# One-hot comparisons against numbers in PSUM, other places for routing, gathers and sums, and products of zeros in four attention steps

## The diff under test

Five things change.

- The place numbers 1 to 20, which a one-hot comparison is made against, are copied once, in step 8, into free columns of PSUM bank 6. The six one-hots in attention steps 24 to 32 read them there; all others read the SBUF constant as before. TensorE's turn of the maxima, which writes bank 6, waits in those steps for the one-hot.
- The first part's routing pieces, which stood in steps 19, 20, 21 and 22, stand in 19, 20, 22 and 23. The counting that ends them comes after the scores of step 24 on TensorE, and after the maximum on VectorE.
- In steps 28, 29, 31 and 32 TensorE multiplies zeros (384 columns into bank 7) between the output product and the scores.
- In the expert tiles the two gathers of a tile stand after chunks 1 and 3, not 2 and 3.
- The sum of experts stands before the gating of chunk 3, not after it; at the end the last tile's down product stands before a turn and a sum.

```diff
+        place_numbers = ps[:, 6, 3 * P:3 * P + CAP]
+        NUMBERS = 8
+        HOT = {24: 0, 26: 1, 28: 2, 30: 3, 31: 4, 32: 5}
...
         def gathered_beside(i, c):
-            if CHUNKS - GATHERS.get(i, 0) <= c:
-                return PARTS[1][0] + sum(GATHERS.get(k, 0) for k in range(i)) + c - (CHUNKS - GATHERS[i])
+            if c % 2 == 1 and i in GATHERS:
+                return PARTS[1][0] + sum(GATHERS.get(k, 0) for k in range(i)) + c // 2
...
-            def one_hot(n):
+            def one_hot(n, numbers=cv["place"]):
+                dve.wait_ge(s_nums, 1)
...
-                                cv["place"].unsqueeze(1).unsqueeze(1).to_broadcast(wide_units), ALU.is_equal
+                                numbers.unsqueeze(1).unsqueeze(1).to_broadcast(wide_units), ALU.is_equal
...
-                if t == 24:
-                    route(0, 5)
...
                 if t < STEPS:
                     maximum(t)
+                if t == 24:
+                    route(0, 5)
...
+                if t == NUMBERS:
+                    v.tensor_copy(place_numbers, cv["place"]).then_inc(s_nums, 1)
...
-                if t in (19, 20, 21, 22):
-                    route(0, t - 19)
-                if t == 22:
-                    route(0, 4)
+                for k in {19: (0,), 20: (1,), 22: (2, 3), 23: (4,)}.get(t, ()):
+                    route(0, k)
...
-                if t in (24, 26, 28, 30, 31, 32):
-                    one_hot({24: 0, 26: 1, 28: 2, 30: 3, 31: 4, 32: 5}[t])
+                if t in HOT:
+                    one_hot(HOT[t], place_numbers)
...
+                    if c == 3 and i - 1 in SUMS and SUMS[i - 1] % 4 == 2:
+                        add_experts(SUMS[i - 1] // 4)
                     gate_part(i, c)
                     if c == 0:
                         last_low_part(i - 1)
-                    if c == 3 and i - 1 in SUMS and SUMS[i - 1] % 4 == 2:
-                        add_experts(SUMS[i - 1] // 4)
...
+            def warm_late(t):
+                pe.wait_ge(s_v, MACROS)
+                pe.wait_ge(s_ht, 5 if t < STEPS - 2 else 6)
+                mm(ps[:, 7, 0:3 * P], zeros[:, 0:P], zeros[:, P:4 * P], start=True, stop=True)
...
                 pe.wait_ge(s_m2, t + 1)
                 used(pe, s_mtc, t)
+                if t == NUMBERS:
+                    pe.wait_ge(s_nums, 1)
+                if t in HOT:
+                    pe.wait_ge(s_oh, HOT[t] + 1)
...
                 if r == 0:
-                    pe.wait_ge(s_on, 21)
+                    pe.wait_ge(s_on, 22)
...
                 if i == 0 and c == 1:
                     pe.wait_ge(s_mtc, STEPS)
+                    pe.wait_ge(s_oh, len(HOT))
...
-                if t == 24:
-                    count_chosen(0)
...
+                if t in (STEPS - 4, STEPS - 3, STEPS - 1, STEPS):
+                    warm_late(t)
                 if t < STEPS + 2:
                     scores(t)
+                if t == 24:
+                    count_chosen(0)
...
             turn_rows(BESIDE)
+            down(NT - 1)
             turn_rows(BESIDE + 1)
             add_up(BESIDE - 1)
-            down(NT - 1)
```

More of the change, by code:

```diff
@@ L230, in build @@
         s_fill = sem("warm_operand_ready")
+        s_nums = sem("place_numbers_ready")
         s_zero = sem("diagonals_cleared")
```

## The computation

```python
x = x + attention(layernorm(x), ctx, ctx)      # 16 heads of 8, softmax over 64 keys
x = x + moe(layernorm(x))

def moe(h):                                    # 4 groups of tokens as 64 sequences here
    probs = softmax(h @ gate_w.T)              # 8 experts
    chosen = top_k(probs, 2)
    place = running_count(chosen)              # in its expert, kept up to a capacity
    dispatch = one_hot(place)                  # token -> (expert, slot)
    rows = einsum(dispatch, h)                 # the gather
    out = (silu(rows @ w1) * (rows @ w3)) @ w2
    return einsum(out, dispatch * probs)
```

## Baseline

| | before |
|---|---|
| time, median of 3 runs | 442.92 us (442.44 to 459.47) |
| the profiled execution | 442.71 us |
| its span in the trace | 440.6 us |
| TensorE busy | 397.9 us (90%), 4212 matmuls |
| VectorE busy | 257.4 us (58%) |
| ScalarE busy | 229.3 us (52%) |
| GpSimd busy | 222.3 us (50%) |
| mean granted TensorE clock | 0.905 |

### One profiled run, no edit

The page is one execution under the profiler, slowest core; times in us unless marked ns, Lnnn a source line. Parts: engine busy times, 40 slices in busy tenths (PEclk is TensorE's granted clock), DMA queues, the critical chain, the costliest instruction groups (busy, mean ns, idle before and its releaser), DMA issues.

```text
span 440.6 us, 10899 instructions
## 1 busy us (share of the span) xinstructions
PE 397.9 (90%) x4212; PEld 328.4 (75%) x4212; DVE 257.4 (58%) x585; ACT 229.3 (52%) x449; POOL 222.3 (50%) x353
## 2 busy tenths in 40 slices
PE   6899899998898999769787899999998989999886
PEld 2578787877687888658565777778996867899775
DVE  6657757669677443443665675756654553565443
ACT  3475657557364431323567455665845554564521
POOL 3658587696927080021863353456665463453310
PEclk9999999999699555556999899999999998999999
DMA  8562541615412312000033333000033333004602
GB/s 234 162 217 40 193 160 65 223 24 203 129 72 58 142 50 85 1 1 0 0 132 132 132 131 132 0 0 3 2 137 126 131 132 132 2 0 150 210 24 73
DMA packets 14401, 42.32 MB, mean 96 GB/s; under 512 B 912, under 2 KB 9616, under 8 KB 11792
## 3 DMA queue, kind: packets, MB, share of 16 engines
q1 hardware_dynamic: 14352, 41.64, 27.8%
HBM read 28.01 MB, written 13.63 MB: 95 GB/s over the span
## 4 chain that ended last, share of the span: by engine, by line
PE 44%; issue 3%; DVE 3%; POOL 1%; DVEq 0%
PE ps L1318 7%; PE ps L1319 7%; PE ps L1320 7%; PE ps L1458 4%; PE ps L1397 4%; PE ps L1400 3%; PE ps L1435 3%; PE ps L1398 3%; PE ps L1414 2%; PE ps L1306 2%; PE ps L1404 1%; PE ps L1405 1%; DVE gated L1009 1%; POOL h_ring L535 0%; DVE slots L986 0%
## 5 line engine op out<-in xcount | busy, mean ns | idle before, releaser
L582 POOL TENSOR_TENSOR gated_lo<-gated,gated_hi 128x240 fp32r<-128x240 f32 (+1 forms) x144 | 94.9, 684 | 108.9 <-ACT gated_hi L706 108.7
L1009 DVE TENSOR_TENSOR gated<-ps,silu 128x480 f32<-128x480 f32 (+1 forms) x96 | 57.7, 602 | 56.2 <-PE ps L1320 22.7
L715 ACT ACTIVATE silu<-ps 128x480 f32<-128x480 f32 (+1 forms) x72 | 37.9, 526 | 70.0 <-PE ps L1320 68.5
L1318 PE MATMUL ps<-slots,w_parts 128*128 128x480 f32 (+1 forms) x168 | 66.4, 395 | 2.6 <-DVE gated L1009 1.6
L644 ACT ACTIVATE probs_t<-ps 128x1024 f32<-128x1024 f32 x32 | 32.8, 1024 | 64.4 <-PE ps L1205 64.4
L1319 PE MATMUL ps<-slots,w_parts 128*128 128x480 f32 (+1 forms) x168 | 61.9, 368 | 0.0
L1320 PE MATMUL ps<-slots,w_parts 128*128 128x480 f32 (+1 forms) x168 | 61.7, 367 | 0.0
L851 DVE TENSOR_REDUCE row_max<-ps 128x16 f32<-128x1024 f32 x32 | 39.2, 1224 | 37.0 <-PE ps L1196 37.0
L1201 PE MATMUL ps<-qx,kx 32*128 32x128 f32 x512 | 58.3, 344 | 0.5 <-issue 0.5
L706 ACT CAST gated_hi<-gated 128x480 fp32r<-128x480 f32 (+1 forms) x96 | 52.4, 546 | 5.4 <-DVE gated L1009 3.7
L1196 PE MATMUL ps<-kx,qx 32*128 32x128 f32 x512 | 50.3, 326 | 2.6 <-issue 1.5
(11 more groups left out here) (119 smaller groups left out, 831.8 us busy)
## 6 DMA issues: line engine op xcount, KB each, us to landing
w_parts<-w_kept SPq DMA_DIRECT2D x12, 1408.0 KB, 6.0
w_kept<-w_parts SPq DMA_DIRECT2D x8, 1408.0 KB, 9.0
w_raw<-in_weights SPq DMA_DIRECT2D x8, 704.0 KB, 5.1
x_all<-in_x SPq DMA_DIRECT2D x8, 256.0 KB, 5.8
ctx_ring<-in_ctx_t SPq DMA_DIRECT2D x8, 256.0 KB, 6.1
out<-x_all SPq DMA_DIRECT2D x8, 256.0 KB, 3.5
aug_raw<-in_aug SPq DMA_DIRECT2D x1, 256.0 KB, 5.0
late_sb<-in_late SPq DMA_DIRECT2D x1, 146.0 KB, 4.1
```

The source lines that it names most:

```text
L582: ins = g.tensor_tensor(gated_lo[i % 2][:, c, cols], gated[:, q % RING, cols], gated_hi[i % 2][:, c, cols].bitcast(F32), ALU.subtract)
L715: s.activation(silu[:, c % 2, 0:n], ps[:, c % 2, 0:n], ACT.Silu).then_inc(s_si, 1)
L1009: v.tensor_tensor(gated[rows, q % RING, 0:n], ps[rows, bank, 0:n], silu[rows, c % 2, 0:n], ALU.mult).then_inc(s_gt, 1)
L1318: mm(to, w_parts[:, slot, 1, cols], hi, start=True, stop=False)
```

## Forecast, written ahead of the run

The prediction took TensorE to set the pace in the attention's second half, at half clock until 206. It summed 442.9 - 14 (that stretch) - 4 (routing) - 1 (gathers and sums) = 424 us, between 414 and 439.

## On the chip

| | before | after |
|---|---|---|
| time, median | 442.68 us of 4 runs (442.19 to 459.47) | 419.12 us of 4 runs (417.24 to 425.83) |
| the profiled execution, and its span | 442.71, 440.6 us | 425.83, 424.0 us |
| TensorE busy | 397.9 us (90%) | 391.3 us (92%) |
| VectorE busy | 257.4 us (58%) | 257.7 us (61%) |
| mean granted TensorE clock, profiled | 0.905 | 0.932 |

What follows compares the result with a forecast made beforehand.

Steps and rivals of the forecast that it cites:

- 18 us into the attention: Attention terms of the sum: 14 us from its second half, 4 us from moving the routing out of step 21.
- The moved gathers and sums I put at 1 us: Expert tiles: the new places of the gathers and sums were to save 1 us.
- the 3.54 us one-hot: Attention step 26: VectorE's comparison, stretched from about 0.48 us beside GpSimd on SBUF, held back the slot copy behind it.
- the idle 1.11 us: Attention step 26: TensorE idle before the next scores, then at half clock until 206; PSUM numbers were to remove the idle.
- If the clock then holds: Attention's second half: 54.19 us of TensorE work shrinks to 31.7; a third to a half returns as waits, saving 12 to 15.
- TensorE idles near the end of the attention: Steps 30 to 34: TensorE busy only 7.32 us of 12; such idle times may drop the clock again, zeros fill some.
- Routing, 3 to 4 us: Attention step 21: moving the routing out shortens the earlier clock drop, 8.00 us at mean clock 0.57, by 3 to 4 us.
- The strongest way to slower, 451 us: Attention: the clock falls anyway, zeros and new waits only lengthen the chain, giving 451 us; slower by over 2%: chance 0.05.
- six new waits of the maxima's turn for the one-hots: Attention, in the slower case: TensorE's turn of the maxima waits for the one-hots six times, about 0.5 us each.
- The zeros, put at 1.3 us each at half clock: Attention, in the slower case: the four products of zeros lengthen the chain by about 1.3 us each, by estimate.

## Review

### Why the prediction was right in its sum and wrong in its split

The forecast was 424 us, between 414 and 439, and faster; measured were 419.12 us, 23.6 us less. That this came out is partly luck: the sum put 18 us into the attention and 1 us into the expert tiles, and the runs show about 9 and 14.5, two errors of opposite sign.

**The main cause.** The change gains most in the expert tiles, 14.5 of the 23.6 us in the profiles, by the places of two things that are small in the diff. First, VectorE's sum of experts now stands ahead of the gating of chunk 3. Before, TensorE waited for it three times, 6.0 us in all, since it stood behind a gating that waits for TensorE's own newest products; behind two of the waits the granted clock was at half for about 3.4 us each. From the copy of tile 12's result to the end the time fell from 111.2 to 101.8 us. With this one place undone in the changed kernel the time rose from 419.12 to 433.36 us, ratio to before 0.9723 (0.9622 to 0.9824) instead of 0.9457, the three waits were back, and the last stretch took 112.2 us. Second, gathers after chunks 1 and 3 instead of 2 and 3 leave time to copy the slots out between them: a wait of 2.15 us ahead of a gather went, from the copy of tile 1 to that of tile 2 it took 9.9 us instead of 13.0, and to that of tile 12 90.2 us instead of 95.3. With the sum of experts alone put back it stayed at 90.2, so this is the gathers'. The last tile's down product, moved ahead of a turn and a sum, is worth little: from the copy of tile 22 to that of tile 23 it took 4.22 us instead of 4.69. With gathers, sums and the last product as before and only the attention changed, the kernel took 436.54 us (0.9806); with these three alone 429.97 us (0.9632).

**"The moved gathers and sums I put at 1 us": the step that failed.** It was off by 13.5 us. The prediction stayed where the clock was lowest for longest and did not ask of the moved operations who waits for them. The waits of TensorE over the expert tiles had it: 2.12, 2.12 and 1.82 us ahead of the sums, without a named releaser, and 2.15 us ahead of a gather.

**The clock in the attention.** The prediction took the 3.54 us one-hot for the cause of the idle 1.11 us, and that for the cause of the half clock. The first half is shown: with the numbers in SBUF the one-hot took 3.31 us again and TensorE idled for 0.88 us, with PSUM 0.47 us and no such wait. The second is not: with the long one-hot and the idle time, but the routing moved, the clock stayed at 1.00 for another 15 us and fell three steps later, as in the changed kernel. In the kernel before, and in that with only the places in the expert tiles changed, it fell after an idle 1.1 us there. What beside the idle time decides it is open.

The Trainium skill ("SBUF — State Buffer", section "Who interferes with whom") says that a VectorE instruction with two SBUF inputs contends with a GpSimd instruction that reads SBUF. The traces agree: 3.54, 3.53 and 3.31 us beside GpSimd's weight splitting with both operands in SBUF, and 0.47 us beside the same run of it with one in PSUM. The three long ones each ended 0.35 us after the GpSimd operations that followed the weight splitting (1.40 us, splitting h), which fits a wait for both.

**"If the clock then holds", 12 to 15 us.** This is the term of the attention that came out too large. The clock held for 10 us more, until about 152, and was then at half for 51 us, where before it was at half for 64 us from 142 on. Two gathers, which write the banks of the scores, waited for VectorE's maximum of those scores, 1.16 and 0.97 us at full clock where it had been 0.96 and 0.59 us at half; half clock began behind the second. That TensorE idles near the end of the attention was said, and so was that this may drop the clock again; the price was not drawn from it. In the profiles, little or nothing was gained from step 27 to tile 1 (89.8 us before; 93.9 after, where the clock fell a second time at 216; 86.1 to 89.9 us in the variants). The attention's gain that the profiles before and after show lies between steps 20 and 27: 6.5 us. For the unprofiled runs, which had a higher clock, 23.6 us less 14.5 leaves 9.1 us by estimate; the kernel with the attention alone changed gives about 8.6 us by its ratio.

**Routing, 3 to 4 us.** This was right in the trace: from the maximum of step 21 to that of step 22 it took 5.35 us instead of 9.43, and with the routing put back alone 9.45 us. The new places also brought a wait that the sum does not have, 0.85 us ahead of the scores at 120 for VectorE's copy of the turned maxima. In the time of the kernel with the routing put back (423.08 us, 0.9459, interval 0.9366 to 0.9551) it cannot be told from the change.

**The strongest way to slower, 451 us.** It asked that the clock fall anyway, and that the zeros and six new waits of the maxima's turn for the one-hots only lengthen the chain. The clock did fall, later. The zeros, put at 1.3 us each at half clock from no row, took 0.91 us twice at full clock and 1.49 and 1.65 us at half, 5.0 us in all, and the mean clock was higher with them; without them the kernel took 422.25 us, ratio 0.9474 (0.9409 to 0.9539), so they neither gain nor lose measurably. The six new waits are not among TensorE's waits in the profile after.

### What to carry to other kernels

For each operation that a change moves, look up who waits for it and on what it waits itself: an operation that frees a buffer for an engine must not stand, in another engine's order, behind work that needs that engine's own latest result. Read a wait of 2 us together with the clock in the stretch behind it; here each such pair cost 3.4 to 3.7 us of a tile (13.0 against 9.6 us, and 14.1 against 10.4). And judge a change in stretches cut at instructions that both kernels have: the stretch from tile 12 to the end took 101.6 to 101.9 us in the five profiles with the new places of gathers and sums, whose spans went from 418.2 to 433.6 us.

### What the runs showed of the hardware

- The granted clock of equal kernels differs from run to run: of the kernel before it was 0.883 to 0.911 over the 18 runs beside the variants, with times of 441.4 to 451.65 us. Some profiles of variants had falls of the clock early in the attention that the changed kernel, equal to them so far, did not have: those with the numbers in SBUF and with the routing put back came to the maximum of step 20 at 114.6 and 113.7 us, the changed kernel at 102.8.
- An idle time of about 1 us was followed by half clock in two kernels (1.11 and 1.10 us) and not in a third (0.88 us) at the same place in the work. Nor does the length alone decide: an idle time of 1.16 us ahead of the same gather was followed by half clock in four profiles and not in two, those of the changed kernel and of it with the numbers in SBUF, where half clock came behind the next, of 0.97 us. The wait of 2.12 us ahead of the sums was followed by about 3.4 us of half clock all six times that it stands in a trace, the one of 1.82 us in one of three.
- A higher mean clock need not show in the time. With the products of zeros it was 0.942 to 0.954 in the runs compared, without them 0.921 to 0.935, and the times agree within their intervals.
